# A gated scan feeding a recurrent layer on one core: the first chunk of x loaded in four pieces by k, a smaller first weight piece, and ten products with zeros in place of fourteen

### Which function is being tuned?

```python
# layer 0, on x
f = sigmoid(x @ W_f.T + b_f);  i = sigmoid(x @ W_i.T + b_i)
candidate = x @ W_h.T + b_h
f, i = f / (f + i + EPS), i / (f + i + EPS)
log_cumprod = cumsum(log(f + EPS), over time)
scaling = exp(log_cumprod[last] - log_cumprod shifted by one step)
hidden = cumsum(scaling * i * candidate) + exp(log_cumprod) * cond
x1 = x + hidden
# layer 1, step by step on x1, with cond @ C + b added to each gate
z = sigmoid(x1 @ W_z + h @ U_z + vz);  r = sigmoid(x1 @ W_r + h @ U_r + vr)
h = (1 - z) * h + z * tanh(x1 @ W + (r * h) @ U + vh)
out = x1 + h
```

### What was edited?

Chunk 0 of x gets an input of its own, `x0`, in which the four blocks `k` lie one after another, each 128 rows of 2 KB; it is loaded in four transfers of 256 KB, and each has its own copy on ScalarE, its own subtraction on VectorE and its own wait on PE. Of the weights, the first half of gate f is loaded as two pieces of 128 output columns, 256 KB each, in rows of 512 B; the first piece is loaded ahead of x, the second behind its four pieces. The other five pieces stay halves. The waits of PE are matched to the pieces (`w1_made`). `WARM` goes from 14 to 10. Nothing else changes in what is computed.

```diff
--- before.py
+++ after.py
@@ -30,7 +30,7 @@
 LOOK = 4
 LAST_LOOK = 9
 PARTS = TC // 2
-WARM = 14
+WARM = 10
 JOINT = TC
 QUICK = 3
 TURNS = 7
@@ -40,7 +40,7 @@
 PRODUCTS = ((0, 0), (1, 0), (0, 1))
 
 
-def build(nc, x, cond, w1, b1, w2, u2, c2, b2, out):
+def build(nc, x, x0, cond, w1, b1, w2, u2, c2, b2, out):
     ctx = ExitStack()
     with ctx:
         def sb(name, n, dt=F32):
@@ -153,10 +153,17 @@
         def by_k(a):
             return a.rearrange("p (k n) -> p k n", k=KT)
 
-        def half256(a, half):
-            return a[:, :, half * 256:(half + 1) * 256]
-
-        W1_ORDER = [(g, half) for half in range(2) for g in range(3)]
+
+        W1_PIECES = [(0, 0, 1), (0, 1, 1), (1, 0, 2), (2, 0, 2), (0, 2, 2), (1, 2, 2), (2, 2, 2)]
+
+        def w1_piece(a, i):
+            g, e, n = W1_PIECES[i]
+            return a[:, :, e * P:(e + n) * P]
+
+        def w1_made(g, e):
+
+            begins = [piece[0:2] for piece in W1_PIECES]
+            return begins.index((g, e)) + 1 if (g, e) in begins else None
         C_ORDER = (1, 2, 0)
         C_STAGE = {1: CR, 2: CH, 0: CZ}
         C_PAIR = {2 * WIDE + 2: 1, 2 * WIDE + 3: 2, 2 * WIDE + 4: 0}
@@ -188,8 +195,8 @@
 
 
 
-        d_w1 = [sem(f"d_w1_{i}") for i in range(6)]
-        d_x0 = [sem("d_x0_0"), sem("d_x0_1")]
+        d_w1 = [sem(f"d_w1_{i}") for i in range(len(W1_PIECES))]
+        d_x0 = [sem(f"d_x0_{k}") for k in range(KT)]
         d_x = [sem(f"d_x_{i}") for i in range(3)]
         d_b1, d_cond, d_b2 = sem("d_b1"), sem("d_cond"), sem("d_b2")
         d_stage = {n: sem(f"d_stage_{n}") for n in range(3, 12)}
@@ -457,18 +464,19 @@
         @block.sync
         def _(sp):
             def load_w1(i):
-                g, half = W1_ORDER[i]
-                sp.dma_start(half256(stage_k(g), half), half256(by_k(staged[g]), half)).then_inc(d_w1[i], 16)
+                g = W1_PIECES[i][0]
+                sp.dma_start(w1_piece(stage_k(g), i), w1_piece(by_k(staged[g]), i)).then_inc(d_w1[i], 16)
 
             def load_stage(n):
                 sp.dma_start(stage_at(n), staged[n]).then_inc(d_stage[n], 16)
 
             load_w1(0)
-            for i, k in enumerate((0, 2)):
-                sp.dma_start(xbuf[0][:, k * 512:(k + 2) * 512], x[0][:, k * 512:(k + 2) * 512]).then_inc(d_x0[i], 16)
+            for k in range(KT):
+                sp.dma_start(xbuf[0][:, k * 512:(k + 1) * 512], x0[k]).then_inc(d_x0[k], 16)
             load_w1(1)
+            load_w1(2)
             sp.dma_start(B1, b1).then_inc(d_b1, 16)
-            for i in range(2, 6):
+            for i in range(3, len(W1_PIECES)):
                 load_w1(i)
             sp.dma_start(CT, cond).then_inc(d_cond, 16)
             sp.dma_start(B2, b2).then_inc(d_b2, 16)
@@ -487,7 +495,7 @@
                 c, h = divmod(q, 2)
                 if h == 0 and c + 3 < NCH:
 
-                    sp.wait_ge(*((s_xlo, c) if c else (s_x0lo, 2)))
+                    sp.wait_ge(*((s_xlo, c) if c else (s_x0lo, KT)))
                     sp.wait_ge(s_maxx, c + 1)
                     sp.dma_start(xbuf[c % 3], x[c + 3]).then_inc(d_x[c % 3], 16)
                 if q in (4, 5):
@@ -565,15 +573,15 @@
         @block.scalar
         def _(act):
             def w1_hi(i):
-                g, half = W1_ORDER[i]
+                g = W1_PIECES[i][0]
                 act.wait_ge(d_w1[i], 16)
-                act.activation(half256(W[:, g, 0], half), half256(stage_k(g), half), ACT.Copy).then_inc(s_w1hi, 1)
+                act.activation(w1_piece(W[:, g, 0], i), w1_piece(stage_k(g), i), ACT.Copy).then_inc(s_w1hi, 1)
 
             w1_hi(0)
-            for i, k in enumerate((0, 2)):
-                act.wait_ge(d_x0[i], 16)
-                act.activation(XS[:, 0, 0, k:k + 2], by_k(xbuf[0])[:, k:k + 2], ACT.Copy).then_inc(s_x0hi, 1)
-            for i in range(1, 6):
+            for k in range(KT):
+                act.wait_ge(d_x0[k], 16)
+                act.activation(XS[:, 0, 0, k], by_k(xbuf[0])[:, k], ACT.Copy).then_inc(s_x0hi, 1)
+            for i in range(1, len(W1_PIECES)):
                 w1_hi(i)
 
             def x_hi(c):
@@ -867,17 +875,16 @@
             dve.memset(HL, 0.0).then_inc(s_hzero, 1)
 
             def w1_lo(i):
-                g, half = W1_ORDER[i]
+                g = W1_PIECES[i][0]
                 dve.wait_ge(s_w1hi, i + 1)
-                dve.tensor_tensor(half256(W[:, g, 1], half), half256(stage_k(g), half), half256(WF[:, g, 0], half),
+                dve.tensor_tensor(w1_piece(W[:, g, 1], i), w1_piece(stage_k(g), i), w1_piece(WF[:, g, 0], i),
                                   ALU.subtract).then_inc(s_w1lo, 1)
 
             w1_lo(0)
-            for i, k in enumerate((0, 2)):
-                dve.wait_ge(s_x0hi, i + 1)
-                dve.tensor_tensor(XS[:, 0, 1, k:k + 2], by_k(xbuf[0])[:, k:k + 2], XF[:, 0, 0, k:k + 2],
-                                  ALU.subtract).then_inc(s_x0lo, 1)
-            for i in range(1, 6):
+            for k in range(KT):
+                dve.wait_ge(s_x0hi, k + 1)
+                dve.tensor_tensor(XS[:, 0, 1, k], by_k(xbuf[0])[:, k], XF[:, 0, 0, k], ALU.subtract).then_inc(s_x0lo, 1)
+            for i in range(1, len(W1_PIECES)):
                 w1_lo(i)
 
             def w1h_largest():
@@ -1375,15 +1382,15 @@
                                 pe.wait_ge(s_w1xhi, W1_SPLIT.index(g) + 1)
                             if n == KT:
                                 pe.wait_ge(s_w1xlo, W1_SPLIT.index(g) + 1)
-                        if c == 0 and a == 0:
+                        if c == 0 and w1_made(g, e) is not None:
                             if n == 0:
-                                pe.wait_ge(s_w1hi, 3 * h + g + 1)
+                                pe.wait_ge(s_w1hi, w1_made(g, e))
                             if n == KT:
-                                pe.wait_ge(s_w1lo, 3 * h + g + 1)
-                        if q == 0 and i == 0 and n in (0, 2):
-                            pe.wait_ge(s_x0hi, n // 2 + 1)
-                        if q == 0 and i == 0 and n == 2 * KT:
-                            pe.wait_ge(s_x0lo, 2)
+                                pe.wait_ge(s_w1lo, w1_made(g, e))
+                        if q == 0 and i == 0 and n < KT:
+                            pe.wait_ge(s_x0hi, n + 1)
+                        if q == 0 and i == 0 and n >= 2 * KT:
+                            pe.wait_ge(s_x0lo, k + 1)
                         if c and h == 0 and i == 0 and n == 0:
                             pe.wait_ge(s_xhi, c)
                         if c and h == 0 and i == 0 and n == 2 * KT:
@@ -1628,6 +1635,7 @@
     bias = lambda *b: np.ascontiguousarray(np.stack([v.reshape(KT, P) for v in b]).transpose(2, 0, 1))
     arrays = {
         "x": np.ascontiguousarray(a["x"].reshape(NCH, BC, T, KT, P).transpose(0, 4, 3, 1, 2).reshape(NCH, P, 2048)),
+        "x0": np.ascontiguousarray(a["x"][:BC].reshape(BC, T, KT, P).transpose(2, 3, 0, 1).reshape(KT, P, 512)),
         "cond": np.ascontiguousarray(a["cond_1024"].reshape(B, KT, P).transpose(2, 1, 0)),
         "b1": bias(a["L0_cond_b_f"], a["L0_cond_b_i"], a["L0_cond_b_h"]),
         "b2": bias(a["L1_cond_b_z"], a["L1_cond_b_r"], a["L1_cond_b"]),
@@ -1640,7 +1648,7 @@
     nc = bacc.Bacc("TRN2", target_bir_lowering=False, num_devices=1)
     aps = {n: nc.dram_tensor(f"in_{n}", list(v.shape), F32, kind="ExternalInput").ap() for n, v in arrays.items()}
     out = nc.dram_tensor("out_y", [NCH, P, 2048], F32, kind="ExternalOutput").ap()
-    build(nc, aps["x"], aps["cond"], [aps[n] for n in ("w1f", "w1i", "w1h")], aps["b1"],
+    build(nc, aps["x"], aps["x0"], aps["cond"], [aps[n] for n in ("w1f", "w1i", "w1h")], aps["b1"],
           [aps[n] for n in ("w2z", "w2r", "w2h")], [aps[n] for n in ("u2z", "u2r", "u2h")],
           [aps[n] for n in ("c2z", "c2r", "c2h")], aps["b2"], out)
     r = run(nc, [{f"in_{n}": v for n, v in arrays.items()}], core_ids=[0])
```

### Where does the old version spend its time?

One profiled execution on the slowest core, in us unless ns is written; L12 is line 12 of the kernel. 1 busy time (PEld: TensorE's weight loads), 2 busy tenths in 40 slices (PEclk: granted clock), 3 DMA queues, 4 the chain that ended last, 5 costly groups with the idle time before them and its releaser, 6 DMA issues.

```text
span 1521.2 us, 57907 instructions
## 1 busy us (share of the span) xinstructions
PE 1509.1 (99%) x24654; PEld 1184.8 (78%) x24654; DVE 1317.1 (87%) x2894; ACT 1061.2 (70%) x2472; POOL 304.1 (20%) x329
## 2 busy tenths in 40 slices
PE   8999999999999999999999999999999999999998
PEld 6875544444444467779999999999999999999998
DVE  7999889999999888988888888888888888887787
ACT  6989799999999844556666666666666666656333
POOL 1100111111111013422222222222222222222222
PEclk9999999999999999999999999999999999999999
DMA  5056356465647978633333333333333333320000
GB/s 197 28 150 209 85 147 177 120 165 136 174 107 120 123 136 99 82 44 30 48 21 48 48 20 48 29 39 48 21 48 48 21 48 21 48 41 3 32 31 31
DMA packets 544162, 116.85 MB, mean 77 GB/s; under 512 B 520096, under 2 KB 526496, under 8 KB 535200
## 3 DMA queue, kind: packets, MB, share of 16 engines
q1 hardware_dynamic: 536896, 82.73, 31.3%
q0 software_dynamic: 7008, 30.41, 10.8%
HBM read 66.47 MB, written 33.55 MB: 66 GB/s over the span
## 4 chain that ended last, share of the span: by engine, by line
PE 98%; DVE 1%; DMA 0%; issue 0%; ACT 0%; SPq 0%; DVEq 0%
PE ps L1392 33%; PE ps L1494 23%; PE ps L1457 22%; PE ps L1506 12%; PE ps L1478 6%; PE ps L1410 2%; PE ps L1359 1%; DMA raw<-in_x 0%; PE ps L1423 0%; DVE ST L1237 0%; DVE AR L1204 0%; DVE RL L1272 0%; DVE HL L1316 0%; ACT ST L841 0%; DVE ST L1323 0%
## 5 line engine op out<-in xcount | busy, mean ns | idle before, releaser
L1392 PE MATMUL ps<-XH,WH 128*128 128x512 f16 x1872 | 404.7, 379 | 0.0
L1392 PEld LDWEIGHTS ps<-XH,WH 128*128 128x128 f16 x1872 | 183.1, 98 | 220.2 <-issue 0.3
L1494 PE MATMUL ps<-HL,U 128*128 128x64 f16 x8016 | 275.3, 193 | 1.8 <-DVE HL L1316 1.7
L1494 PEld LDWEIGHTS ps<-HL,U 128*128 128x128 f16 x8016 | 259.1, 98 | 8.2 <-issue 3.1
L1605 POOL TENSOR_TENSOR ST<-ST 128x256 f32<-128x256 f32 x127 | 107.7, 848 | 460.9 <-ACT ST L834 460.9
L812 ACT ACTIVATE ST<-ST 128x128 f32<-128x128 f32 x254 | 72.0, 310 | 170.2 <-DVE ST L1237 170.0
L1506 PE MATMUL ps<-HL,U 128*128 128x64 f16 x4064 | 163.1, 194 | 0.0
L1237 DVE SCALAR_TENSOR_TENSOR ST<-ps,dn,AR 128x128 f32<-128x128 f32 (+1 forms) x320 | 108.6, 372 | 46.8 <-PE ps L1506 44.1
L1237 DVE SCALAR_TENSOR_TENSOR ST<-ps,dn,XP 128x128 f32<-128x128 f32 x315 | 107.4, 372 | 40.6 <-PE ps L1506 38.1
L1506 PEld LDWEIGHTS ps<-HL,U 128*128 128x128 f16 x4064 | 138.6, 98 | 0.1
L1494 PEld LDWEIGHTS ps<-RL,U 128*128 128x128 f16 x3952 | 131.8, 98 | 6.1 <-issue 1.0
(11 more groups left out here) (194 smaller groups left out, 2963.5 us busy)
## 6 DMA issues: line engine op xcount, KB each, us to landing
x_scratch<-AR SPq DMA_DIRECT2D x16, 1024.0 KB, 5.3
AR<-in_x POOLq DMA_DIRECT2D x15, 1024.0 KB, 8.2
AR<-HB POOLq DMA_DIRECT2D x11, 1024.0 KB, 7.0
raw<-x_scratch SPq DMA_DIRECT2D x88, 128.0 KB, 4.4
out_y<-raw SPq DMA_DIRECT2D x11, 1024.0 KB, 4.6
raw<-in_x SPq DMA_DIRECT2D x10, 1024.0 KB, 7.6
ST<-in_x SPq DMA_DIRECT2D x5, 1024.0 KB, 7.5
out_y<-AR SPq DMA_DIRECT2D x4, 1024.0 KB, 4.4
```

Of the source, the lines that this page charges most:

```text
L1392: op = pe.matmul(ps[b][:, :], v[:, g, wp, k, e * P:(e + 1) * P], y[:, xp, k, :], start=n == 0, stop=n == 11)
L1494: pe.matmul(ps[b][:, col:col + B], U[:, g, uh, k, e * P:(e + 1) * P], S[:, k, 0], start=opens, stop=False, skip_group_check=True)
```

### How fast was the old version?

| | |
|---|---|
| time, median of 3 runs | 1522.3 us (1522.21 to 1522.66) |
| profiled execution, its own time | 1523.06 us |
| span of its profile | 1521.2 us |
| mean granted TensorE clock | 0.998 |
| PE busy | 1509.1 us (99%), 24654 products |
| DVE busy | 1317.1 us (87%) |
| ACT busy | 1061.2 us (70%) |
| POOL busy | 304.1 us (20%) |
| chain that ended last | PE 98%, DVE 1% |

### Did it help?

Run time stayed within half a per cent, down by 0.14%.

The changed kernel takes 1520.65 us in the median of 22 runs (1518.6 to 1522.36), the kernel before 1522.82 in 22 runs beside it (1521.26 to 1524.61). The ratio is 0.9986, 95% interval 0.998 to 0.9991: 0.14% faster, which lies within the 0.2% set ahead, though the interval does not reach 1. The difference of the medians is 2.2 us, where 2.6 was forecast. The profiled execution took 1520.18 us with a span of 1518.3 (1523.06 and 1521.2 before).

A forecast was written before the change was run, and what follows sets the result against it. TensorE's unbroken run, held by the second half of x's first chunk, was taken to bound the kernel. An earlier run (2.4 us) plus the clock (0.2) gave 2.6 us, from 1522.3 to 1519.7 us, range 1517.8 to 1521.5.

The forecast's parts named there:

- What bounds it: TensorE's unbroken run from 10.33 us, held by the second half of x's first chunk; the kernel ends earlier as it does.
- When the pieces land: First chunk of x: first piece at 4.9 us, the others 0.85 apart (bounds 0.61 and 1.12), the fourth at 7.45.
- a sign that it was wrong: Pieces of x more than 1.2 us apart, a second weight piece after 9.5 us, or a wait at chunk 3.
- The start of the run: TensorE's fourth product at 8.14 us, run 2.19 us earlier with one product more done: 2.4 us gained (0.65 to 3.3).
- The covers: Low parts of x and later weight pieces are ready before TensorE's run wants them; the thinnest cover is 0.8 us.
- The zeros and the clock: Ten start-up products of zeros for fourteen cost nothing; TensorE's clock falls once, as long, costing 1.4 us, not 1.6.
- SyncE's queue: Three more issues put gate i's half about 1.7 us later; the issues stay ahead of the data.
- Who must keep up: VectorE has 1.75 us of slack at chunk 3 and comes forward up to 2.99 us; gains up to 4.7 pass.
- The clock that does not fall: Rival, 32%: TensorE's clock stays full early on, saving the whole 1.6 us; gain 4.0 us, time 1518.3.
- Pieces that come no faster: Rival, 13%: x's pieces stay 1.12 us apart and the short weight rows are late; gain 0.65 to 1.8, about 1521.1.
- A start paid by each small transfer: Rival, 5%: x's pieces do not overlap, landing 3.3 us apart; 4.9 us slower, 1527.2.
- The sum: Whole kernel: 2.4 us from the run's start plus 0.2 from the clock, 2.6 us; 1522.3 becomes 1519.7 us.

The follow-up runs named there:

- the old rows: The changed kernel with the four pieces of x's first chunk read from where x lay before, 2 KB out of every 8: 1522.04 us, ratio 0.9998.
- two queues: First weight piece issued by ScalarE, against the changed kernel with fourteen zeros and its first group's products ordered as their parts are made: 1518.33 us, ratio 0.997.
- fourteen zeros: The changed kernel with fourteen products of zeros at the start, as before it, in place of ten: 1519.55 us, ratio 0.998.
- first pair of profiles: First profiled executions of the changed kernel and the kernel before, 1520.18 and 1523.06 us; the second pair repeats both kernels, 1521.06 and 1522.92 us.
- the first eight experiments: The eight follow-up kernels listed from fourteen zeros to x in two, each run beside the kernel before: medians from 1518.67 to 1522.39 us.
- x in two: The changed kernel with x's first chunk in two pieces of 512 KB from the new copy, two copies and two subtractions: 1522.39 us, ratio 0.9997.
- the first half whole: The changed kernel with the first weight piece again the half of 512 KB, in one transfer ahead of x: 1521.97 us, ratio 0.9995.

### Why was the prediction right, and which of its steps missed?

*What bounds it.* Shown. The 2.61 us won by the 73rd product reached layer 1 unchanged.

*When the pieces land.* The first piece of x came at 4.69 (4.9 taken), the fourth was copied from 7.77 (7.45 taken). The distance was mis-sized in kind: not 0.85 each but 1.75, 0.65 and 0.68, 1.03 on the mean, and the first gap moves from one execution to the next: the second piece's copy started anywhere from 6.10 to 7.32 in six executions with the same transfers. The first gap is over 1.2 us, which the prediction had named as a sign that it was wrong; the two short gaps behind it made up for part of that. The reason given for 0.85, that each piece lies in one stretch of DRAM, is borne out only in part: with the old rows the gain is gone from the time, but in the one trace it was the first piece that came late, and the mean distance was 0.90, not above the change's.

*The start of the run.* 8.45 in place of 8.14, so 0.3 us of the 2.4 was missing. The longest wait between two of the first products was 1.18 us, not 0.7. The covers held: no product waited behind the fourth.

*The zeros and the clock.* As forecast, the cut itself gained nothing, and the clock fell once for as long as before. 1 us of it, not 0.4, lay ahead of the run; that gave 0.45 us in place of 0.2 and made up for most of the late start. What the forecast called a little likelier than not is decided, in these traces, by the cut to ten: with fourteen the clock stayed at 1.00.

*SyncE's queue.* Gate i's half was issued 1.56 us later (4.14 for 2.58) and still landed earlier. But that the issues are no limit holds for it and, by the one trace with two queues, not for x, whose pieces came sooner when they were issued sooner.

*Who must keep up.* As worked out: VectorE came forward by 2.60 us, and its slack at chunk 3 is still about 1.7 us.

*The rivals.* The clock that does not fall is the kernel with fourteen zeros: its 73rd product 3.8 us before the old one, where 4.0 had been worked out. Pieces that come no faster are the kernel with the old rows. A start paid by each small transfer is refuted by copies 0.65 us apart. Two halves of 512 KB and four quarters of 256 KB, queued one behind another, had their last byte in place within 0.4 us of each other, the quarters later, and the quarters' own scatter is larger (their last copy started from 7.70 to 8.75 in six executions). The Trainium skill (DMA: Bandwidth & Descriptors, Bandwidth, Measured) asks for transfers of at least 1 MiB, measured there with GpSimd issuing; between these two sizes on SyncE's queue the traces show no price clear of the scatter.

*The sum.* 2.6 us forecast, 2.61 by the 73rd product of the first pair of profiles, 1.30 in the second, 2.2 between the medians. That the first agrees to 0.01 is luck: two misses cancel, the late start and the clock. The 1519.7 us was counted from 1522.3; from the 1522.82 measured beside the change it would have been 1520.2, where 1520.65 came out.

### What carries over to other kernels?

Where TensorE waits for its first operands, count three things: when the last operand of the unbroken run lands, how many products are done by then, and how much of the slow clock lies after that moment. Do what can be done with the parts at hand in the order in which they arrive, and fill the wait with enough work that the clock does not fall, but not so much that it runs past the landing. When an operand is cut into pieces, try it with each piece in one stretch of DRAM: here the gain was gone without that.

### What did the runs show of the hardware?

In the kernel before, mean clock and time go together across executions. Of 60 executions of the kernel before, run beside the first eight experiments, seven had a mean granted clock of 0.997 (median 1523.8 us), 38 of 0.998 (1522.8), 14 of 0.999 (1521.0) and one of 1.000 (1520.25). With fourteen zeros in the changed kernel 10 of 11 had 0.999 or 1.000, with ten 8 of 22. But this figure is not a clean sign of a fall, nor of a fast run. The end of the span counts in it: in the change the clock is at 0.50 again from 1516.2 us, behind the last product. The time ahead of the first rise, which came between 4.05 and 7.05 us in the 13 traces, counts as full. So the profiled execution of x in two has 0.999 with 3.4 us of half clock in its run, and with the first half whole the four executions at 0.999 or 1.000 were slower (median 1522.2) than the six at 0.998 (1521.4).

The clock fell in the changed kernel although no gap between TensorE's products ahead of it was over 1.18 us, and with the old rows it stayed at 0.50 until 14.8 although TensorE was busy 1.25 us of the two from 8 to 10 and all of the time from 10 on.

What makes the second piece of x late, by up to 1.2 us from one execution to the next, stays open. So does why the first piece is late from the old rows. The Trainium skill, in DMA: Bandwidth & Descriptors (Latency and other measured facts), tells of copies slowed by a row pitch of a large power of two, far larger than the 8 KB of the old rows, and calls the cause an inference; the old rows were slower here (first copy at 6.21 for 4.69, last at 8.90 for 7.77), but no run shows by what.
